# Attention with two heads on 64 partitions, and their score products as 64-row matmuls in pairs

## The chip, the cores and the metric

One core of one Trainium2 chip. The metric is the device time of one execution in microseconds (us), median over the runs. The core has five engines: TensorE (PE; its weight loads are listed apart as PEld), VectorE (DVE), ScalarE (ACT), GpSimd (POOL) and SyncE (SP), which issues most DMAs.

## The reference

Cross attention with 16 heads of 8 columns, then a feed-forward stage of 16 experts, of which each row uses 2, and a shared one. x is 4 x 512 rows of 128; the context has 154 rows for each of the 4 batches.

```python
# attention
q = (layernorm(x) @ Wq.T + bq), k = (ctx @ Wk.T + bk), v = (ctx @ Wv.T + bv)    # 16 heads of 8
scores = jnp.einsum('bhqd,bhkd->bhqk', q, k) / jnp.sqrt(8)
scores = jnp.where(mask == 0, -jnp.inf, scores)          # mask: 512 x 154, keys past a length
out = jnp.einsum('bhqk,bhkd->bhqd', softmax(scores), v)
x = x + out @ Wo.T + bo
# experts: the two largest of layernorm(x) @ Wg, their softmax as gates
h = silu(xf @ W1[e] + b1[e]) * (xf @ W11[e] + b11[e])
y = y + (h @ W2[e] + b2[e]) * gates[:, e, None]
z = silu(xf @ Ws1 + bs1) * (xf @ Ws11 + bs11) @ Ws2 + bs2
x = x + y + z
```

## The kernel before

The attention runs over 4 batches `b` of 512 queries, and in each over 4 groups `g` of 4 heads; a group counted through is `m`. Every engine has its program written out by hand in one order, and engines wait for each other by counting semaphores (`reach` waits for a count). The work of three groups is interleaved: in group `g`'s turn TensorE multiplies its transposed scores, takes the row maxima's products of group `g + 1`, and projects keys and queries of group `g + 2`.

*Operands.* Queries and keys are held as fp32r in a stack of rows. For each group, `qs` and `ks` hold on partitions 0 to 95 three blocks of 32 rows (4 heads of 8): one high, one low part and one high, so that one product gives high x high, low x high and high x low. The projections `queries` and `keys` (L1060, L1054) write each block's rows at once, since the weights are stacked by `stacked` (L1411). ScalarE copies (`q_hi` L911, `k_hi` L905), and VectorE subtracts (`q_stack` L537, `key_stack` L530). Partitions 96 to 99 of `qs` take the negated row maximum of each head. GpSimd's `key_stacks` (L785) makes four copies of `ks`, one for each head, by multiplying with a mask of rows `C_SELM` and adding `C_SELO`, a one on the row of this head's maximum; `ksl` holds the last 26 keys of the four heads side by side.

*Row maxima.* `score_rows(b, m, q)` (L1073) handles a quarter `q` of 128 queries. For each of two pairs of heads `a` it multiplies the mask (bf16, 128 rows, identity as weights, L1081) into bank `KS_ + a` and adds the product of 96 rows (L1082): 2 heads x 154 keys = 308 columns. VectorE's `row_max` (L544) reduces each bank into `mpad`. The bank comes free by `max_done`. `turn_max` (L1085) transposes `mpad`, and ScalarE's `q_max_rows` (L917) copies the maxima onto `qs`.

*Transposed scores.* `scores(b, m, t)` (L1097): t = 0 is the last 26 keys of all four heads (mask of 32 rows, L1103, then a product with `ksl`), t = 1 to 4 the first 128 keys of one head each (mask L1108 and product L1110, 512 columns, 128 rows), into the banks `ST_` and `ST_ + 1` in turn. ScalarE's `exponent` (L922) takes the exponential of each and frees the bank by `exp_done`. `weighted` (L1112) multiplies them with the values: t = 0 over the full width (L1120), t = 1 to 4 in four strips of 32 columns (L1124). `outputs` (L936) copies the sums.

Between these, TensorE carries the work of the batch before: `turn_batch`, `project`, `turn_normed`, `logits`, `rank_rows`; `values` stands in the fourth group. VectorE picks the experts and counts slots, and GpSimd sends rows. Behind the attention come the shared expert and 48 tiles of the experts; the change doesn't touch them.

## Time and profile before

| | before |
|---|---|
| median of 3 runs | 367.12 us (363.63 to 368.58) |
| profiled execution | 364.32 us |
| its span in the trace | 362.5 us |
| mean granted TensorE clock | 0.959 |
| PE busy | 295.1 us (81%) |
| PEld busy | 213.2 us (59%) |
| DVE busy | 213.5 us (59%) |
| ACT busy | 160.7 us (44%) |
| POOL busy | 125.7 us (35%) |

The profiled execution is one of its own; the span is the part of it between the first and the last record. Busy is the share of the span in which an engine has a record open. The records of matmuls overlap, because they are pipelined, and their ends are modelled; the distance between two starts tells more of what one costs. Idle time is shown in brackets with the engine and the line that ended it.

### The profile page before, as it was taken

To read this page: it belongs to the slowest core of one execution; us is meant where nothing else is said; L and a number is where in the kernel's file an instruction comes from. 1 tells how busy PE (TensorE), PEld (TensorE's weight loads), DVE (VectorE), ACT (ScalarE), POOL (GpSimd) and SP (SyncE) were. 2 spreads that over 40 slices of the span, in tenths; PEclk is the share of its full clock that TensorE was granted. 3 is DMA by queue.
4 is the path that set the end of the run, shared out by engine and by line. 5 is a ranking of instruction groups with operands and counts; after the bars stand their busy time and mean duration, and the time that the engine had idled before them with its cause. 6 is when DMAs were issued, how large, how long until landed. Compare 5 with 4: busy or idle time off the path is not lost.

```text
span 362.5 us, 6285 instructions
## 1 busy us (share of the span) xinstructions
PE 295.1 (81%) x1866; PEld 213.2 (59%) x1882; DVE 213.5 (59%) x714; ACT 160.7 (44%) x319; POOL 125.7 (35%) x204
## 2 busy tenths in 40 slices
PE   0157998999998999989959888588799999999910
PEld 0045555556564565645635567476798898988800
DVE  7857756654847777567842686463355445535505
ACT  1322664456855557635644562522144434334300
POOL 0443232222122235352560007162045455555540
PEclk9999999999999999999996999699999999999965
DMA  8990000000000000000010001025377687787237
GB/s 277 343 400 22 2 0 1 2 0 4 0 0 2 0 4 22 24 15 2 13 47 2 0 1 47 15 70 169 86 208 207 209 254 213 216 234 195 80 88 298
DMA packets 22177, 34.15 MB, mean 94 GB/s; under 512 B 2944, under 2 KB 11872, under 8 KB 22016
## 3 DMA queue, kind: packets, MB, share of 16 engines
q1 hardware_dynamic: 19584, 28.46, 25.9%
q0 software_dynamic: 2560, 5.28, 4.2%
q8 instruction: 17, 0.28, 0.3%
q14 instruction: 16, 0.13, 0.1%
HBM read 24.21 MB, written 9.52 MB: 93 GB/s over the span
## 4 chain that ended last, share of the span: by engine, by line
PE 63%; DVE 17%; ACT 5%; issue 5%; DMA 3%; another core or an unknown queue 3%; SPq 1%; POOL 1%; POOLq 0%; DVEq 0%; ACTq 0%
PE ps L1340 7%; DVE mpad L548 6%; PE ps L1334 6%; PE ps L1352 5%; PE ps L1110 5%; PE ps L1081 4%; PE ps L1124 4%; PE ps L1082 4%; PE ps L1041 4%; PE ps L1043 3%; PE ps L1120 3%; PE ps L1267 3%; PE ps L1042 3%; PE ps L1094 3%
## 5 line engine op out<-in xcount | busy, mean ns | idle before, releaser
L548 DVE TENSOR_REDUCE mpad<-ps 128x2 f32<-128x308 f32 x128 | 55.3, 472 | 39.6 <-PE ps L1082 35.5
L862 POOL DMA_INDIRECT result_rows<-yo,dest x48 | 45.9, 956 | 55.8 <-DVE yo L764 46.0
L790 POOL TENSOR_SCALAR ks<-k_stack,cst 128x160 fp32r<-128x160 f32 x64 | 29.8, 479 | 100.4 <-DVE k_stack L533 100.4
L927 ACT ACTIVATE pf<-ps 128x512 f32<-128x512 f32 x80 | 46.4, 597 | 20.4 <-PE ps L1124 10.7
L755 DVE SCALAR_TENSOR_TENSOR e_h<-ps,wu,e_s 128x128 f32<-128x128 f32 x96 | 29.1, 345 | 38.6 <-PE ps L1340 33.9
L1028 ACT ACTIVATE e_s<-ps,wu 128x128 f32<-128x128 f32 x96 | 28.8, 368 | 50.1 <-PE ps L1334 49.0
L828 POOL DMA_INDIRECT slot_rows<-xr,slot x32 | 31.2, 976 | 47.7 <-DVE slot L457 39.2
L1082 PE MATMUL ps<-ks,qs 96*128 96x308 f32 x128 | 46.2, 416 | 0.0
L1081 PE MATMUL ps<-mq_b,identb 128*128 128x308 bf16 x128 | 38.8, 308 | 5.7 <-DVE mpad L548 3.5
L1110 PE MATMUL ps<-qs,ks 128*128 128x512 f32 x64 | 37.5, 588 | 2.2 <-ACT pf L927 0.9
L1081 PEld LDWEIGHTS ps<-mq_b,identb 128*128 128x128 bf16 x128 | 12.5, 98 | 34.2 <-issue 27.4
L1352 PE MATMUL ps<-wd,e_h 128*128 x192 | 32.5, 292 | 0.0
L1340 PE MATMUL ps<-x_t,wu 128*128 128x128 f32 x192 | 30.2, 280 | 2.1 <-DVE e_h L755 1.7
L1334 PE MATMUL ps<-x_t,wu 128*128 128x128 f32 x192 | 29.4, 276 | 2.1 <-ACT x_t L1020 1.3
L1340 PEld LDWEIGHTS ps<-x_t,wu 128*128 128x128 f32 x192 | 25.2, 192 | 3.8 <-DVE e_h L755 3.8
L1334 PEld LDWEIGHTS ps<-x_t,wu 128*128 128x128 f32 x192 | 25.3, 192 | 2.5 <-issue 2.5
L914 ACT ACTIVATE q_part<-ps,mbq,cst 128x512 fp32r<-128x512 f32 x16 | 12.4, 777 | 31.4 <-PE ps L1043 31.4
L1082 PEld LDWEIGHTS ps<-ks,qs 96*128 96x128 f32 x128 | 26.0, 204 | 0.0
L1352 PEld LDWEIGHTS ps<-wd,e_h 128*128 128x128 f32 x192 | 25.2, 191 | 1.4 <-issue 0.2
L994 ACT ACTIVATE f_s<-ps,vec 128x512 f32<-128x512 f32 x16 | 10.9, 687 | 27.5 <-PE ps L1043 18.2
L683 DVE SCALAR_TENSOR_TENSOR f_h<-ps,vec,f_s 128x512 f32<-128x512 f32 x16 | 11.9, 746 | 15.0 <-ACT f_s L994 8.3
L764 DVE TENSOR_SCALAR yo<-ps,gate 128x128 f32<-128x128 f32 x48 | 16.6, 345 | 5.3 <-PE ps L1352 4.4
(196 smaller groups left out, 578.4 us busy)
## 6 DMA issues: line engine op xcount, KB each, us to landing
wu<-w_up SPq DMA_DIRECT2D x48, 258.0 KB
slot_rows<-zero SPq DMA_DIRECT2D x1, 3120.0 KB, 18.6
xg<-slot_rows SPq DMA_DIRECT2D x12, 260.0 KB
wd<-w_down SPq DMA_DIRECT2D x1, 2048.0 KB, 11.7
xo<-result_rows SPq DMA_DIRECT2D x4, 512.0 KB, 5.4
xs<-x SPq DMA_DIRECT2D x1, 1024.0 KB, 4.9
out<-xs SPq DMA_DIRECT2D x4, 256.0 KB, 2.3
w_raw<-w_shared SPq DMA_DIRECT2D x2, 384.0 KB, 6.6
```

Of the source, the lines that this page charges most:

```text
L548: dve.tensor_reduce(mpad[:, m % 2, q, 96 + 2 * a:98 + 2 * a], ps[:, KS_ + a, 0:2 * SK].rearrange("p (c k) -> p c k", c=2), AX.X, ALU.max, ...
L755: dve.scalar_tensor_tensor(out=e_h[:, n % RH, cols], in0=ps[:, B_ + n % 2, cols], scalar=wu[:, n % RW, 2 * H + 2 + c:2 * H + 3 + c], in1=e ...
L790: pool.tensor_scalar(ks[:, HG * (m % 4) + j, :], k_stack[:, m % 2, :], cst[:, C_SELM + j:C_SELM + j + 1], cst[:, C_SELO + j:C_SELO + j + 1 ...
L828: pool.indirect_dma_start(out=slot_dram[:, :], out_offset=bass.IndirectOffsetOnAxis(ap=slot[:, k, t:t + 1], axis=0), in_=xr[k][:, t, :], i ...
L862: pool.indirect_dma_start(out=result_dram[:, :], out_offset=bass.IndirectOffsetOnAxis(ap=dest[:, n:n + 1], axis=0), in_=yo[:, n % 4, :], i ...
L927: act.activation(pf[:, n % RP, :], ps[:, ST_ + n % 2, :], ACT.Exp, scale=DK ** -0.5).then_inc(exp_done, 1)
L1081: pe.matmul(o, identb[:, :], mq_b[:, q:q + 1, :].to_broadcast([P, 2, SK]), start=True, stop=False)
L1082: pe.matmul(o, qs[0:96, m % 4, P * q:P * q + P], ks[0:96, h:h + 2, 0:SK], start=False, stop=True).then_inc(smax_mm, 1)
L1110: pe.matmul(o, lhs, qs[:, g, :], start=False, stop=True).then_inc(st_mm, 1)
L1334: last = pe.matmul(ps[:, A_ + n % 2, P * c:P * c + P], wu[:, n % RW, P * c:P * c + P], rows, start=True, stop=True)
L1340: last = pe.matmul(ps[:, B_ + n % 2, P * c:P * c + P], wu[:, n % RW, H + P * c:H + P * c + P], rows, start=True, stop=True)
L1352: last = pe.matmul(o, e_h[:, n % RH, P * c:P * c + P], wd[:, bass.ds(e, 1), D * c:D * c + D].rearrange("p a n -> p (a n)"), start=False, s ...
```

## The change

The rows are laid out anew. Instead of four heads on 96 partitions and four maxima on 96 to 99, each half of 64 partitions now holds two heads: two rows for their maxima, then 3 x 2 x 8 = 48 rows of data (`stacked`, `stacked_bias` and `constants` make that layout). A product of a pair of heads, or of one head, therefore needs the 64 rows of its half only.

In `score_rows` both masks are multiplied first, and then the two products, each with 64 rows of another half, into the two banks. `scores` is split into `last_scores` (t = 0, as before) and `pair_scores`, which does two heads, one of each half, with two masks and then two products. `ORDER` tells `weighted` which head stands where. TensorE's order is changed with it: one pair at the place of t = 2, one between quarters 2 and 3; t = 1 is no longer done in the turn of the group before. ScalarE takes the exponentials in an order that goes with it. The maxima are copied in two pieces of 2 rows instead of one of 32. GpSimd makes two stacks instead of four, and `ksl` by a multiply with `C_HALF`.

The diff, without some unchanged lines:

```diff
@@ -29,6 +29,8 @@
...
 NG, HG = 4, 4
+HALF = P // 2
+ORDER = (0, 2, 1, 3)
 NE, H = 16, 256
@@ -48,6 +50,7 @@
...
 C_SELM = 130
+C_HALF = 132
 C_SELO = 134
@@ -167,6 +170,8 @@
...
 
+        ksl = sa("ksl", [P, NG, HG, 32], F32R)
+
         setup = ExitStack()
@@ -180,7 +185,7 @@
...
         k_part, k_stack = sa("k_part", [P, 2, SKP], F32R), sa("k_stack", [P, 2, SKP])
-        ks, ksl = sa("ks", [P, NH, SKP], F32R), sa("ksl", [P, NG, HG, 32], F32R)
+        ks = sa("ks", [P, 2 * NG, SKP], F32R)
         v_all = sa("v_all", [P, 2, D])
@@ -529,7 +534,7 @@
...
                 reach(dve, k_part_done, b, 4, m + 1)
-                reach(dve, ks_done, b, 16, 4 * m - 4)
+                reach(dve, ks_done, b, 8, 2 * m - 2)
                 dve.scalar_tensor_tensor(out=k_stack[:, m % 2, :], in0=ps[:, Q_, 0:SKP],
@@ -545,7 +550,7 @@
...
                     reach(dve, smax_mm, b, 32, 8 * m + 2 * q + a + 1)
-                    dve.tensor_reduce(mpad[:, m % 2, q, 96 + 2 * a:98 + 2 * a],
+                    dve.tensor_reduce(mpad[:, m % 2, q, HALF * a:HALF * a + 2],
                                       ps[:, KS_ + a, 0:2 * SK].rearrange("p (c k) -> p c k", c=2),
@@ -786,14 +791,17 @@
...
                 reach(pool, st_mm, b, 20, 5 * m + 5 - 20)
-                for j in range(HG):
-                    pool.tensor_scalar(ks[:, HG * (m % 4) + j, :], k_stack[:, m % 2, :],
-                                       cst[:, C_SELM + j:C_SELM + j + 1],
-                                       cst[:, C_SELO + j:C_SELO + j + 1], ALU.mult, ALU.add).then_inc(ks_done, 1)
-
-                reach(pool, ks_done, b, 16, 4 * m + 4)
-                pool.tensor_copy(ksl[:, m % 4, :, :],
-                                 ks[:, HG * (m % 4):HG * (m % 4) + HG, P:SKP].bitcast(F32)).then_inc(ksl_done, 1)
+                u = 2 * (m % 4)
+                for i in range(2):
+                    pool.tensor_scalar(ks[:, u + i, :], k_stack[:, m % 2, :], cst[:, C_SELM + i:C_SELM + i + 1],
+                                       cst[:, C_SELO + i:C_SELO + i + 1], ALU.mult, ALU.add).then_inc(ks_done, 1)
+
+                reach(pool, ks_done, b, 8, 2 * m + 2)
+                full = [P, 2, 2, 32]
+                pool.tensor_tensor(ksl[:, m % 4, :, :].rearrange("p (a i) k -> p a i k", a=2),
+                                   ks[:, u:u + 2, P:SKP].bitcast(F32).unsqueeze(1).to_broadcast(full),
+                                   cst[:, C_HALF:C_HALF + 2].unsqueeze(2).unsqueeze(3).to_broadcast(full),
+                                   ALU.mult).then_inc(ksl_done, 1)
 
@@ -917,7 +925,10 @@
...
                 reach(act, mt_mm, b, 4, m + 1)
-                act.activation(qs[96:128, m % 4, :], ps[96:128, M_, :], ACT.Copy).then_inc(qmax_done, 1)
+                for a in range(2):
+                    rows = slice(HALF * a, HALF * a + 2)
+                    last = act.activation(qs[rows, m % 4, :], ps[rows, M_, :], ACT.Copy)
+                last.then_inc(qmax_done, 1)
 
@@ -948,26 +959,26 @@
...
                     exponent(b, g, 0)
-                    exponent(b, g, 1)
                     if g == 0 and b >= 2:
                         gate_exp(b - 2)
+                    if g or b:
+                        outputs(b, g - 1)
+                    exponent(b, g, 1)
+                    exponent(b, g, 2)
                     if next2:
                         k_hi(b, g + 2)
-                    if g or b:
-                        outputs(b, g - 1)
                     if g == 1 and b:
                         turned_outputs(b, -1)
-                    exponent(b, g, 2)
                     if g == 1 and not last:
...
                     exponent(b, g, 3)
+                    exponent(b, g, 4)
                     if g == 2 and b:
...
                         q_max_rows(b, g + 1)
-                    exponent(b, g, 4)
                     if g == 3 and last:
@@ -1073,13 +1084,15 @@
...
                 reach(pe, qs_done, b, 4, m + 1)
-                reach(pe, ks_done, b, 16, 4 * m + 4)
+                reach(pe, ks_done, b, 8, 2 * m + 2)
+                o = [ps[:, KS_ + a, 0:2 * SK].rearrange("p (c k) -> p c k", c=2) for a in range(2)]
                 for a in range(2):
                     reach(pe, max_done, b, 32, 8 * m + 2 * q + a - 1)
-                    o = ps[:, KS_ + a, 0:2 * SK].rearrange("p (c k) -> p c k", c=2)
-                    h = HG * (m % 4) + 2 * a
-                    pe.matmul(o, identb[:, :], mq_b[:, q:q + 1, :].to_broadcast([P, 2, SK]), start=True, stop=False)
-                    pe.matmul(o, qs[0:96, m % 4, P * q:P * q + P], ks[0:96, h:h + 2, 0:SK],
+                    pe.matmul(o[a], identb[:, :], mq_b[:, q:q + 1, :].to_broadcast([P, 2, SK]), start=True, stop=False)
+                u = 2 * (m % 4)
+                for a in range(2):
+                    half = slice(HALF * a, HALF * a + HALF)
+                    pe.matmul(o[a], qs[half, m % 4, P * q:P * q + P], ks[half, u:u + 2, 0:SK],
                               start=False, stop=True).then_inc(smax_mm, 1)
@@ -1094,20 +1107,26 @@
...
 
-            def scores(b, m, t):
-
-                n, g = 5 * m + t, m % 4
+            def last_scores(b, m):
+
+                n, g = 5 * m, m % 4
                 reach(pe, exp_done, b, 20, n - 1)
                 o = ps[:, ST_ + n % 2, :]
-                if t == 0:
-                    pe.matmul(o, repb[:, :, :], mkl_b[:, :], start=True, stop=False)
-                    reach(pe, qmax_done, b, 4, m + 1)
-                    reach(pe, ksl_done, b, 4, m + 1)
-                    lhs = ksl[:, g, :, :]
-                else:
-                    pe.matmul(o, identb[:, :], mk_b[:, :], start=True, stop=False)
-                    lhs = ks[:, HG * g + t - 1, 0:P]
-                pe.matmul(o, lhs, qs[:, g, :], start=False, stop=True).then_inc(st_mm, 1)
+                pe.matmul(o, repb[:, :, :], mkl_b[:, :], start=True, stop=False)
+                reach(pe, qmax_done, b, 4, m + 1)
+                reach(pe, ksl_done, b, 4, m + 1)
+                pe.matmul(o, ksl[:, g, :, :], qs[:, g, :], start=False, stop=True).then_inc(st_mm, 1)
+
+            def pair_scores(b, m, i):
+
+                n, g = 5 * m + 1 + 2 * i, m % 4
+                o = [ps[:, ST_ + (n + a) % 2, :] for a in range(2)]
+                for a in range(2):
+                    reach(pe, exp_done, b, 20, n + a - 1)
+                    pe.matmul(o[a], identb[:, :], mk_b[:, :], start=True, stop=False)
+                for a in range(2):
+                    half = slice(HALF * a, HALF * a + HALF)
+                    pe.matmul(o[a], ks[half, 2 * g + i, 0:P], qs[half, g, :], start=False, stop=True).then_inc(st_mm, 1)
 
@@ -1120,7 +1139,7 @@
...
                 else:
-                    j = t - 1
+                    j = ORDER[t - 1]
                     last = pe.matmul(ps[32 * j:32 * j + 32, O_, :], vx[:, HG * g + j, :], pf[:, n % RP, :],
@@ -1188,7 +1207,7 @@
...
                     next1, next2 = not last or g + 1 < NG, not last or g + 2 < NG
-                    scores(b, g, 2)
+                    pair_scores(b, g, 0)
                     if next2:
@@ -1199,14 +1218,13 @@
...
                         turn_batch(b, -1)
-                    scores(b, g, 3)
                     if next1:
                         score_rows(b, g + 1, 2)
+                    pair_scores(b, g, 1)
                     if g == 1 and b:
...
                         turn_normed(b, -1)
-                    scores(b, g, 4)
                     if next1:
@@ -1219,8 +1237,7 @@
...
                     if next1:
-                        scores(b, g + 1, 0)
-                        scores(b, g + 1, 1)
+                        last_scores(b, g + 1)
                     for t in range(1, 5):
@@ -1244,8 +1261,7 @@
...
             pe.wait_ge(xlo_done, B)
-            scores(0, 0, 0)
-            scores(0, 0, 1)
+            last_scores(0, 0)
             score_rows(0, 1, 0)
@@ -1378,11 +1394,14 @@
...
     c[:, C_ID:C_ID + P] = np.eye(P)
-    c[:, C_MQ] = p // 32 == 1
-    c[:, C_MK] = p // 32 == 2
-    for j in range(HG):
-        c[:, C_SELM + j] = (p < 96) & ((p % 32) // DK == j)
-        c[:, C_SELO + j] = p == 96 + j
+    row = p % HALF - 2
+    data = (row >= 0) & (row < 6 * DK)
+    c[:, C_MQ] = data & (row // DK % 3 == 1)
+    c[:, C_MK] = data & (row // DK % 3 == 2)
+    for i in range(2):
+        c[:, C_SELM + i] = data & (row // (3 * DK) == i)
+        c[:, C_SELO + i] = p % HALF == i
+        c[:, C_HALF + i] = p // HALF == i
     c[:, C_EPS] = EPS
@@ -1410,10 +1429,16 @@
...
 
-        return np.tile(np.asarray(w).T.reshape(D, NG, 1, 32), (1, 1, 4, 1)).reshape(D, NG * P)
+        w = np.asarray(w).T.reshape(D, NG, 2, 2, 1, DK)
+        rows = np.zeros((D, NG, 2, HALF), w.dtype)
+        rows[..., 2:2 + 6 * DK] = np.tile(w, (1, 1, 1, 1, 3, 1)).reshape(D, NG, 2, 6 * DK)
+        return rows.reshape(D, NG * P)
 
     def stacked_bias(v):
-        return np.tile(np.asarray(v).reshape(NG, 1, 32), (1, 4, 1)).reshape(NG, P).T
+        v = np.asarray(v).reshape(NG, 2, 2, 1, DK)
+        rows = np.zeros((NG, 2, HALF), v.dtype)
+        rows[..., 2:2 + 6 * DK] = np.tile(v, (1, 1, 1, 3, 1)).reshape(NG, 2, 6 * DK)
+        return rows.reshape(NG, P).T
 
...
 

```

TensorE in the turn of the second group of the first batch, from the scores that follow a call of score rows down to quarter 2, before (`mk_b` and `mq_b` are the masks, `ks` and `qs` keys and queries, `c_hi` and `c_lo` the context, x2 means two such in a row):

```order
L1108 MATMUL ps<-mk_b,identb 128x512
L1110 MATMUL ps<-qs,ks 128x512
L1041 MATMUL ps<-c_hi,wk_hi 128x160
L1042 MATMUL ps<-c_lo,wk_hi 128x160
L1043 MATMUL ps<-c_hi,wk_lo 128x160
L1081 MATMUL ps<-mq_b,identb 128x308
L1082 MATMUL ps<-ks,qs 128x308
L1081 MATMUL ps<-mq_b,identb 128x308
L1082 MATMUL ps<-ks,qs 128x308
L1108 MATMUL ps<-mk_b,identb 128x512
L1110 MATMUL ps<-qs,ks 128x512
```

The same place after the change:

```order
L1126 MATMUL ps<-mk_b,identb 128x512 x2
L1129 MATMUL ps<-qs,ks 128x512 x2
L1052 MATMUL ps<-c_hi,wk_hi 128x160
L1053 MATMUL ps<-c_lo,wk_hi 128x160
L1054 MATMUL ps<-c_hi,wk_lo 128x160
L1091 MATMUL ps<-mq_b,identb 128x308 x2
L1095 MATMUL ps<-ks,qs 128x308 x2
L1091 MATMUL ps<-mq_b,identb 128x308 x2
L1095 MATMUL ps<-ks,qs 128x308 x2
L1126 MATMUL ps<-mk_b,identb 128x512 x2
L1129 MATMUL ps<-qs,ks 128x512 x2
```

Masks and products no longer alternate but come two by two, and quarters 1 and 2 follow each other with no score between them.

ScalarE in the turn of one group, before (`pf` the exponentials, `k_part` and `q_part` the copies of keys and queries, `o_s` the outputs, `qs` the maxima):

```order
L927 ACTIVATE pf<-ps 128x512 x3
L908 ACTIVATE k_part<-ps,mbk,cst 128x160
L939 ACTIVATE o_s<-ps 128x512
L927 ACTIVATE pf<-ps 128x512 x2
L914 ACTIVATE q_part<-ps,mbq,cst 128x512
L920 ACTIVATE qs<-ps 32x512
```

And after:

```order
L938 ACTIVATE pf<-ps 128x512
L950 ACTIVATE o_s<-ps 128x512
L938 ACTIVATE pf<-ps 128x512 x2
L916 ACTIVATE k_part<-ps,mbk,cst 128x160
L938 ACTIVATE pf<-ps 128x512 x2
L922 ACTIVATE q_part<-ps,mbq,cst 128x512
L930 ACTIVATE qs<-ps 2x512 x2
```

The last exponential of a group (before, the first of the x3) now stands ahead of the query copy, the outputs ahead of the second exponential, and the maxima take two copies.

## Rows read from the trace of the kernel before

In rows of a timeline the numbers at the front are the start and the length in us; x4 at the end means that many instructions. In rows by form the numbers behind the bar are the busy time in us and the mean of one in ns, then the idle time before them.

**Rows 1.** The page: busy time, share of the span and instructions of each engine.

```profile
PE 295.1 (81%) x1866; PEld 213.2 (59%) x1882; DVE 213.5 (59%) x714; ACT 160.7 (44%) x319; POOL 125.7 (35%) x204
```

**Rows 2.** Busy time by stretch: length, PE, PEld, DVE, ACT, POOL, clock, DMA.

```profile
35.95:190.86 154.91, 143.22 (x818) 84.79 (x833) 103.09 (x317) 90.82 (x156) 54.14 (x121) 1.00 0.03 8
```

**Rows 3.** Waits of TensorE in 35.95:190.86: total us, times, longest us.

```profile
PE ps L1094 <- DVE mpad L548: 3.8, 5, 2.5
PE ps L1081 <- DVE mpad L548: 3.5, 6, 0.9
PE ps L1110 <- ACT pf L927: 0.9, 1, 0.9
...
PEld ps L1094 <- DVE mpad L548: 11.2, 16, 2.7
```

**Rows 4.** Groups of instructions by line and form, TensorE.

```profile
L1082 PE MATMUL ps<-ks,qs 96*128 96x308 f32 x128 | 46.2, 416 | 0.0
L1081 PE MATMUL ps<-mq_b,identb 128*128 128x308 bf16 x128 | 38.8, 308 | 5.7 <-DVE mpad L548 3.5 <-issue 1.2 <-DVE qs L540 0.8
L1110 PE MATMUL ps<-qs,ks 128*128 128x512 f32 x64 | 37.5, 588 | 2.2 <-ACT pf L927 0.9 <-issue 0.7 <-DVE mpad L548 0.7
...
L1110 PE MATMUL ps<-qs,ksl 128*128 128x512 f32 x16 | 8.3, 520 | 0.4 <-ACT qs L920 0.4
```

**Rows 5.** Timeline of TensorE's matmuls in one group of the first batch.

```profile
52.69 1.02 PE L1120 MATMUL ps<-pf,vl 128*128 128x512 f32 x2
53.55 0.60 PE L1136 MATMUL ps<-cst,o_s 128*128 128x128 f32 x4
54.08 0.38 PE L1103 MATMUL ps<-mkl_b,repb 32*128 32x512 bf16 x1
54.39 0.50 PE L1110 MATMUL ps<-qs,ksl 128*128 128x512 f32 x1
54.74 0.39 PE L1108 MATMUL ps<-mk_b,identb 128*128 128x512 bf16 x1
54.78 0.58 PE L1110 MATMUL ps<-qs,ks 128*128 128x512 f32 x1
55.29 1.06 PE L1124 MATMUL ps<-pf,vx 128*32 128x512 f32 x8
56.28 0.30 PE L1081 MATMUL ps<-mq_b,identb 128*128 128x308 bf16 x1
56.32 0.41 PE L1082 MATMUL ps<-ks,qs 96*128 96x308 f32 x1
56.58 0.31 PE L1081 MATMUL ps<-mq_b,identb 128*128 128x308 bf16 x1
...
56.91 0.58 PE L1110 MATMUL ps<-qs,ks 128*128 128x512 f32 x1
57.33 0.24 PE L1041 MATMUL ps<-c_hi,wk_hi 128*128 128x160 f32 x1
```

**Rows 6.** The same timeline, later in the group.

```profile
59.74 0.29 PE L1081 MATMUL ps<-mq_b,identb 128*128 128x308 bf16 x1 [0.91 <-DVE mpad L548]
...
61.42 0.40 PE L1041 MATMUL ps<-x_hi,wq_hi 128*128 128x512 f32 x1
61.66 0.40 PE L1042 MATMUL ps<-x_lo,wq_hi 128*128 128x512 f32 x1
...
63.58 0.60 PE L1136 MATMUL ps<-cst,o_s 128*128 128x128 f32 x4
```

**Rows 7.** Timeline of VectorE in the same group.

```profile
56.77 0.86 DVE L548 TENSOR_REDUCE mpad<-ps 128x2 f32<-128x308 f32 x2 [2.00 <-PE ps L1082]
```

**Rows 8.** Timeline of ScalarE in this group.

```profile
53.10 0.59 ACT L920 ACTIVATE qs<-ps 32x512 fp32r<-32x512 f32 x1
```

**Rows 9.** Timeline of TensorE at the first product of the first group.

```profile
37.26 0.50 PE L1110 MATMUL ps<-qs,ksl 128*128 128x512 f32 x1 [0.36 <-ACT qs L920]
```

**Rows 10.** Timeline of GpSimd in the same group.

```profile
60.38 1.84 POOL L790 TENSOR_SCALAR ks<-k_stack,cst 128x160 fp32r<-128x160 f32 x4 [6.74 <-DVE k_stack L533]
```

## The prediction

> **What bounds the kernel now.** I read the shares of the engines first. TensorE is busy for 81% of the span, VectorE for 59% and ScalarE for 44% [rows 1]. Nearly all that the change touches lies between the first turning of the row maxima (L1094) at 35.95 us and the last at 190.86 us; a short prologue stands before it. In this stretch TensorE shows 143 us of work in 155 us at a granted clock of 1.00, its upper level of 2.4 GHz [rows 2]. The waits say the same: what TensorE waits for VectorE's maxima there is 3.8 + 3.5 us, and for ScalarE's exponentials 0.9 us [rows 3] (its weight loads show some 11 us more in front of the turning of the maxima, but they are loads that may start ahead of their matmul, not time lost on the array). So TensorE's own sequence sets the end. A microsecond added to its sequence comes out nearly whole, and one removed comes back only as far as VectorE's maxima are ready in time. The stage behind the attention starts from its results and is untouched, so a shift passes through.
>
> A busy share can't price a matmul, because records overlap. I take prices from the distances between starts. The score-row code issues 128 mask and 128 product matmuls of 308 columns, the score code 64 products of 512 columns with a mask ahead of each and 16 of the last keys [rows 4]. Some masks' records are missing, as the one ahead of 56.91 in rows 5. Starts in one group [rows 5]: mask and product of 308 columns take 0.30 us (56.28 to 56.58), so 0.15 each. A product of 512 columns takes 0.24 us (61.42 to 61.66, [rows 6]). Its mask starts 0.04 us ahead of it (54.74, 54.78), so mask and product of 512 take 57.33 - 56.91 + 0.04 = 0.46 us, and the mask 0.22.
>
> **The change, part by part.** (1) *Products in pairs.* 64 calls of the score rows and 32 pairs of scores replace two products by two of 64 rows each that may run at the same time. If they do, one stream per pair goes: 64 x 0.15 + 32 x 0.24 = **-17.3 us**. That two matmuls on separate parts of the array do run together, the trace shows for columns: eight passes of 512 in four strips of 32 columns take 55.29 to 56.28, 0.99 us, where two full-width passes take 52.69 to 53.55, 0.86 us [rows 5].
>
> (2) *Switches of the array's shape.* In a row of matmuls of one shape, the next starts 0.16 us before the record of the last ends: 61.66 against 61.42 + 0.40 [rows 6], or 53.55 against 52.69 + 1.02 [rows 5]. At four places of each group the shape changes, and each time the next starts only 0.07 us before that end: 54.08 against 53.55 + 0.60 (into the 32-row mask L1103), 54.39 against 54.08 + 0.38 (out of it), 55.29 against 54.78 + 0.58 (into the strips), 56.28 against 55.29 + 1.06 (out) [rows 5]. So a switch costs 0.09 us, in four kinds alike. The 96-row product is no such switch: 56.32 stands inside the mask begun at 56.28. The change makes the products 64-row matmuls between 128-row masks, so every pair is entered and left by a switch: 2 x 96 x 0.09 = **+17.3 us**. The Trainium skill, "TensorEngine Tiling (Array Packing)", under "Tiling Modes", Key Properties, says that changing the tiling mode drains the engine, while changing only the tile does not; the trace agrees with 0.09 us for 32 rows and 32 columns, and no row shows it for 64.
>
> (3) *Weights behind a switch.* Where nothing switches, the product's weights load under the mask's stream. Behind the 32-row mask they don't: the 128-row product at 54.39 lasts 0.50 us where a 512-column one lasts 0.40, and it holds the next off for 0.35 us (to 54.74) instead of 0.24 [rows 5, 6]. That is 0.11 us for 128 columns of weights. In the change each pair of products comes behind a switch. If both halves load together, that is 96 x 0.11 = **+10.6 us**; if the loads hide after all, 0; if one follows the other, 21.2. I take 10.6: the four strips at 55.29 show no four loads in a row, since the whole group of them costs only 0.13 us more than the full-width pair, of which 0.09 is the switch.
>
> Per call: score rows 0.30 + 0.15 + 0.18 + 0.11 = 0.74 instead of 0.60 us; a pair of scores 0.44 + 0.24 + 0.18 + 0.11 = 0.97 instead of 0.92 us. Together 64 x 0.14 + 32 x 0.05 = **+10.6 us**.
>
> (4) *The order around the maxima.* Both masks now stand before both products, so no product of a quarter of queries starts before both maxima of the last quarter are taken. And quarters 1 and 2 now stand next to each other. From the end of a quarter's stream it takes 0.16 us to the end of its record, 0.04 us to VectorE (56.77 after 56.32 + 0.41), and 0.86 us for two reductions [rows 5, 7], then about 0.05 us back: 1.1 us, where the second mask would otherwise start after 0.24 us. The wait is some 0.87 us. In eight of the fifteen groups with such rows, values, rank rows or turned outputs stand between the two quarters and fill it; in seven (three of the first batch, two of the second, one in each later) only the switch does: 6.1 us. The same groups waited already, behind the score that stood there (0.91 us at 59.74, [rows 6]; 3.5 us in all [rows 3]). Net I take **+3 us**, bounds 0 and 6. Behind the waiting mask stand all of TensorE's later matmuls, and ScalarE's exponentials wait for those.
>
> (5) *ScalarE.* Two copies of 2x512 replace one of 32x512 that takes 0.59 us [rows 8]. No row shows a copy of 2 partitions; its 512 columns are the same, so I price it at 0.59 too (bounds: nothing and 0.59): 16 x 0.59 = 9.4 us on an engine with 91 us of work in 155 [rows 2]. The copy ended at 53.69 and the product that needs it began at 54.39 [rows 5, 8], so 0.70 us of cover take it in; without that cover it would cost up to 0.6 us in each group. At the first group there is none (0.36 us of waiting at 37.26, [rows 9]): **+0.6 us**. The outputs' copy moves ahead of the second exponential, and the last exponential ahead of the query copy; both banks are read before TensorE's masks come back to them, more than one call of score rows later, so I put these at nothing; were that cover gone, one copy of 0.6 us would show in each group.
>
> (6) *GpSimd.* Two key stacks of 0.46 us replace four (1.84 us together), and a multiply of 128 columns replaces a cast [rows 10]. The four end at 62.22 and the cast right behind, while their first reader stands one period (10 us) behind 56.28. Hidden before and after: 0 us.
>
> Sum: 10.6 + 3 + 0.6 = 14.2 us. Against the profiled execution's own 364.3 us (a span of 362.5 and 1.8 around it) that is 378.5; that execution is 2.8 us below the median of the runs, 367.1, so I forecast **381 us**, 3.8% slower.
>
> **The rivals.** *A, the other sign: the 64-row products need no switch.* The 96-row product changes rows without one [rows 5], and perhaps 64 rows do too. Then the weights load under the masks, and parts 2 and 3 fall away: -17.3, +3.6 for parts 4 and 5, and some 2 us given back where VectorE, with 103 us of work in 155 [rows 2], is now late: about 355 us. It decides if the next mask starts 0.16 and not 0.07 us before the products' end. Against it speak the four switches, the same to 0.01 us. The Trainium skill, "TensorE: Matmul & The Clock Gate", Part 3, gives matmuls packed by rows a start only some 4 ns after each other and lets weights for other rows load under running ones; by that rule taken alone, the time would be this rival's.
>
> *B, the loads hide, the switches don't.* Streams saved and switches cancel, and 3.6 us stay: 371 us, within 2%. For it speaks that the 32-row switch is one single place; against it, that its product shows the 0.11 us in all groups alike (a mean of 520 ns over sixteen [rows 4]).
>
> *C, the halves don't help each other.* If the loads follow one another, 10.6 us more: 392. If the streams do, 17.3 more: 398. For it: no row shows two row halves together. Against it: the strips of columns do overlap.
>
> **How the numbers follow.** My forecast's mechanism gets 0.59 (its own range 375 to 389, by the bounds of part 4 and 0.01 us in each switch), A 0.12 (350 to 359), B 0.17 (367 to 374), C 0.12 (390 to 400). From 367 to 392 lie the first, B and half of C, 0.82. About 2% is what a measurement can tell from no change, that is 360 to 374.5 us. Faster: A, 0.12. Same: B and a little of the forecast, 0.19. Slower: the rest, 0.69.
>
> **What would show it.** Right, if between the second mask and the first 64-row product, and again behind the products, starts stand 0.07 us before the last record's end; if two products start within 0.01 us of each other; if the first product of a pair shows about 0.1 us more than the 0.41 of now; if a plain group takes 11 us where it takes 10.0 (53.55 to 63.58, [rows 5, 6]), with a wait for the maxima at the second mask of quarter 2. The forecast is wrong if masks and products run on without the extra 0.09 us, if the second product starts a whole stream behind the first, or if the waits for VectorE grow by more than 6 us, which would mean that the order and not the array sets the time.

## The result and the profile after

| | before | after |
|---|---|---|
| median | 365.8 us (10 runs) | 390.9 us (10 runs) |
| ratio, with its 95% interval | | 1.067 (1.061 to 1.072) |
| profiled execution, its span | 364.3, 362.5 us | 394.8, 393.0 us |

The change makes the kernel 6.7% slower, 24.4 us on 365.8. Forecast were 381 us and 3.8% slower. Medians are of all executions and the ratio is of the fast ones alone, those within 1.5% of the fastest of their kernel, so 24.4 us is a little less than the 25.1 between the medians; the profiled execution of the change, 394.8 us at a mean granted clock of 0.927, is not among the fast ones.

The page of the changed kernel: busy time and share, and the clock that TensorE was granted, in tenths, in 40 slices.

```profile
PE 320.7 (82%) x1866; PEld 208.6 (53%) x1882; DVE 216.1 (55%) x714; ACT 169.3 (43%) x335; POOL 113.2 (29%) x172
...
PEclk9999569999999599995899899989999999999985
```

TensorE has 26 us more of records than in [rows 1], VectorE 2.6 us more, GpSimd 12.5 us less. The second row holds what I had not reckoned with: 5 and 6 tenths in slices 5 and 6, and 5 again in 14 and in 19.

The first and last turning of the maxima in the changed kernel (minimum, median and maximum of one in ns, then first and last start), and the busy time of two stretches as in [rows 2]:

```profile
L1107 PE MATMUL ps<-cst,mpad x64: 272/273/421, 38.7 to 224.8; 128*128 128x128 f32 x64
```

```profile
38.00:56.00 18.00, 15.61 (x43) 6.92 (x44) 8.27 (x17) 7.55 (x12) 2.08 (x7) 0.53 0.00 1
66.00:127.00 61.00, 56.73 (x300) 27.24 (x304) 33.26 (x93) 34.97 (x61) 9.21 (x26) 1.00 0.00 1
```

The stretch of [rows 2] took 154.9 us before; its counterpart takes 186 us, 31 us longer. It also starts 2.7 us later (38.66 instead of 35.95), and what stands behind it took 3 us less in this execution, so that the span grew by 30.5. The loss lies in the attention and its prologue. From 38 to 56 us the granted clock was 0.53 in the mean, so nearly all at 1.2 GHz; in the 61 us from 66 on it was 1.00, 2.4 GHz.

What the change does to TensorE is best seen at full clock. The timeline of its matmuls in the changed kernel, the place of [rows 5, 6]:

```profile
56.33 1.06 PE L1143 MATMUL ps<-pf,vx 128*32 128x512 f32 x8
57.33 0.44 PE L1091 MATMUL ps<-mq_b,identb 128*128 128x308 bf16 x2
57.69 0.41 PE L1095 MATMUL ps<-ks,qs 64*128 64x308 f32 x2
58.03 0.61 PE L1126 MATMUL ps<-mk_b,identb 128*128 128x512 bf16 x2
58.57 0.50 PE L1129 MATMUL ps<-qs,ks 64*128 64x512 f32 x2
59.00 0.34 PE L1052 MATMUL ps<-c_hi,wk_hi 128*128 128x160 f32 x1
59.18 0.27 PE L1053 MATMUL ps<-c_lo,wk_hi 128*128 128x160 f32 x1
...
60.84 0.60 PE L1091 MATMUL ps<-mq_b,identb 128*128 128x308 bf16 x2 [0.66 <-DVE mpad L553]
...
63.05 0.41 PE L1095 MATMUL ps<-ks,qs 64*128 64x308 f32 x2
63.38 0.50 PE L1052 MATMUL ps<-x_hi,wq_hi 128*128 128x512 f32 x1
63.72 0.39 PE L1053 MATMUL ps<-x_lo,wq_hi 128*128 128x512 f32 x1
63.95 0.39 PE L1054 MATMUL ps<-x_hi,wq_lo 128*128 128x512 f32 x1
64.41 0.66 PE L1107 MATMUL ps<-cst,mpad 128*128 128x128 f32 x4
```

- Two products of one pair take 0.41 us together (57.69, x2), as long as one took alone [rows 5]: they do run at the same time.
- Each switch of the array's shape is there: 57.69 stands 0.08 us before the masks' end at 57.77, and 58.03 stands 0.07 before 57.69 + 0.41. Without a switch it is 0.16.
- A call of score rows takes 58.03 - 57.33 = 0.70 us instead of 0.60. A pair of scores takes 59.00 - 58.03 = 0.97 instead of 0.92. The products of the pair last 0.50 us, where projections of as many columns last 0.40 [rows 6]: their weights load in the open, with no other matmul running over the load. The score rows' products still last 0.41, as before; by the starts 0.07 us is left for their load (0.70 less 0.30, 0.15 and 0.18).
- The first fp32r product behind a leaving switch loads its weights in the open too: 59.00 to 59.18, 0.18 us, where 57.33 and 57.41 stood 0.08 apart before, and 63.38 to 63.72, 0.34 us, where [rows 6] have 0.24. My sum did not have this. The row of before, right behind the last of [rows 5]:

```profile
57.41 0.28 PE L1042 MATMUL ps<-c_lo,wk_hi 128*128 128x160 f32 x1
```

- The plain group from 64.41 to 75.39, all at a granted clock of 1.00, takes 10.98 us, where the group of [rows 5, 6] takes 10.0. That is the 11 us that the prediction named, and 0.66 us of waiting for the maxima stands ahead of quarter 2 (60.84).

The waits of VectorE for the score rows, in the kernel before and in the changed one (total us, times, longest):

```profile
DVE mpad L548 <- PE ps L1082: 35.5, 33, 2.5
```

```profile
DVE mpad L553 <- PE ps L1095: 66.7, 54, 3.6
```

VectorE waits 31 us longer for products than before, and some of that is the low clock of this execution. TensorE's own waits for the maxima did not grow: 7.0 us in the stretch, where it had 8.0 (3.8, 3.5 and 0.7). TensorE is late, not VectorE.

### The profile page after: what moved, and what is told of

It is laid out like the page before. It is cut to its first block, busy times and chain, and to the rows that moved or that the text cites. A ratio compares the mean times of both kernels' runs of the same rounds, so it can differ in the third digit from the quotient of the medians.

```text
span 393.0 us, 6269 instructions
## 1 busy us (share of the span) xinstructions
PE 320.7 (82%) x1866; PEld 208.6 (53%) x1882; DVE 216.1 (55%) x714; ACT 169.3 (43%) x335; POOL 113.2 (29%) x172
## 4 chain that ended last, share of the span: by engine, by line
PE 70%; DVE 10%; issue 6%; ACT 6%; DMA 3%; another core or an unknown queue 3%; SPq 1%; POOL 1%; POOLq 0%; DVEq 0%; ACTq 0%
PE ps L1091 7%; PE ps L1356 6%; PE ps L1095 6%; PE ps L1350 5%; PE ps L1368 5%; PE ps L1052 5%; PE ps L1126 4%; DVE mpad L553 4%; PE ps L1129 4%; PE ps L1139 4%; PE ps L1143 4%; PE ps L1054 3%; PE ps L1053 3%; PE ps L1283 3%; PE ps L1107 3%
## 5 line engine op out<-in xcount | busy, mean ns | idle before, releaser
L553 DVE TENSOR_REDUCE mpad<-ps 128x2 f32<-128x308 f32 x128 | 55.4, 473 | 67.2 <-PE ps L1095 66.7
L938 ACT ACTIVATE pf<-ps 128x512 f32<-128x512 f32 x80 | 44.3, 595 | 66.8 <-PE ps L1129 57.0
L796 POOL TENSOR_SCALAR ks<-k_stack,cst 128x160 fp32r<-128x160 f32 x32 | 15.1, 480 | 140.9 <-DVE k_stack L538 140.9
L1091 PE MATMUL ps<-mq_b,identb 128*128 128x308 bf16 x128 | 33.7, 331 | 7.9 <-DVE mpad L553 4.9
L1095 PE MATMUL ps<-ks,qs 64*128 64x308 f32 x128 | 28.9, 447 | 0.0
L1091 PEld LDWEIGHTS ps<-mq_b,identb 128*128 128x128 bf16 x128 | 9.9, 104 | 29.5 <-issue 25.1
L1126 PE MATMUL ps<-mk_b,identb 128*128 128x512 bf16 x48 | 18.1, 428 | 5.8 <-ACT pf L938 2.8
L1005 ACT ACTIVATE f_s<-ps,vec 128x512 f32<-128x512 f32 x16 | 10.9, 687 | 27.6 <-PE ps L1054 18.2
L1095 PEld LDWEIGHTS ps<-ks,qs 64*128 64x128 f32 x128 | 13.2, 203 | 17.2 <-issue 15.4
L930 ACT ACTIVATE qs<-ps 2x512 fp32r<-2x512 f32 x32 | 18.8, 587 | 6.5 <-PE ps L1107 6.0
```

The costliest lines, as they stand in the source:

```text
L553: dve.tensor_reduce(mpad[:, m % 2, q, HALF * a:HALF * a + 2], ps[:, KS_ + a, 0:2 * SK].rearrange("p (c k) -> p c k", c=2), AX.X, ALU.max, ...
L938: act.activation(pf[:, n % RP, :], ps[:, ST_ + n % 2, :], ACT.Exp, scale=DK ** -0.5).then_inc(exp_done, 1)
L1091: pe.matmul(o[a], identb[:, :], mq_b[:, q:q + 1, :].to_broadcast([P, 2, SK]), start=True, stop=False)
L1095: pe.matmul(o[a], qs[half, m % 4, P * q:P * q + P], ks[half, u:u + 2, 0:SK], start=False, stop=True).then_inc(smax_mm, 1)
L1126: pe.matmul(o[a], identb[:, :], mk_b[:, :], start=True, stop=False)
```

## The experiments

Each ran beside the kernel before on one chip, and ratios are to that. The kernel before took 365.8 us beside the change, 364.9 beside e1 to e4, 365.0 beside e6 to e9 and 368.1 beside e10 and e11, so medians of different rows can't be subtracted to the microsecond. The ratios of e10 and e11 rest on three executions of the kernel before, and their intervals are wide.

| run | what | median us | ratio (95%) |
|---|---|---|---|
| the change | | 390.9 | 1.067 (1.061 to 1.072) |
| e1_order_only | before, new order, 96-row and 128-row products | 369.4 | 1.012 (1.008 to 1.016) |
| e11_masks_first | before, only both masks ahead of both products | 370.2 | 1.017 (1.008 to 1.027) |
| e7_two_copies | before, a second copy of the maxima | 366.6 | 1.006 (1.002 to 1.010) |
| e9_score_pairs_only | the change, score rows with 128 rows | 377.5 | 1.034 (1.026 to 1.041) |
| e2_no_pairs | 64-row products, none in a pair | 450.7 | 1.239 (1.227 to 1.251) |
| e3_keys_between | the change, keys between quarters 1 and 2 | 385.9 | 1.064 (1.055 to 1.073) |
| e6_prologue_fill | the change, 12 spare matmuls | 386.4 | 1.050 (1.046 to 1.054) |
| e10_keys_and_fill | both, with 20 spare matmuls | 382.5 | 1.051 (1.037 to 1.065) |
| e4_merged | the change, 26 switches in and out fewer | 397.1 | 1.091 (1.084 to 1.098) |
| e8_inside | the change, keys and queries between masks and products | 401.3 | 1.103 (1.101 to 1.106) |

### Is it the order or the array?

The order alone, put on the kernel before:

```diff
-                for a in range(2):
-                    (wait for max_done; mask a; product a)
+                for a in range(2):
+                    (wait for max_done; mask a)
+                for a in range(2):
+                    pe.matmul(o[a], qs[0:96, ...], ks[0:96, h:h + 2, 0:SK], ...)
```

with the turn of a group on TensorE and ScalarE as in the change.

> The kernel before with the new order alone: both masks ahead of both products, quarters 1 and 2 next to each other, one pair at the place of t = 2, ScalarE's order as in the change. Products keep their 96 and 128 rows, so the array is not switched for them. If the switches carry the loss (my theory), only the waits of part 4 are left: about +3 us to the kernel before, 366 to 372. If the order carries it (rival), most of the 25 us: 385 or more. The change came out some 11 us above my sum; if the waits were sized too small, this run shows it as 375 to 380.

369.4 us, 1.2% more: 4.4 us of the 24.4. So the order is not what costs most; the layout in halves is. Then which part of the order? Only the lines of the diff above were kept:

> The kernel before with one thing changed: in score rows both masks come ahead of both products. Nothing else of the order moves. The order as a whole cost 1.2% (4.4 us). If the neighbourhood of quarters 1 and 2 carries that (part 4 gave it 0.87 us in seven groups), this run costs 1 to 2 us, from second masks that wait for the second maximum. If the masks' order carries it, 4 us.

1.7%, with an interval (0.8 to 2.7%) that holds the whole order's 1.2%: the two are not told apart. The traces agree. From the first turning of the maxima to the last it is 154.9 us before, 159.9 with the whole order and 160.8 with the masks alone. So the masks' place accounts for the order's loss, and quarters 1 and 2, to whose neighbourhood I had given the wait, need not be neighbours for it. TensorE's timeline in this kernel:

```profile
48.21 0.44 PE L1080 MATMUL ps<-mq_b,identb 128*128 128x308 bf16 x2
...
50.18 0.39 PE L1109 MATMUL ps<-mk_b,identb 128*128 128x512 bf16 x1
50.22 0.59 PE L1111 MATMUL ps<-qs,ks 128*128 128x512 f32 x1
50.86 0.60 PE L1080 MATMUL ps<-mq_b,identb 128*128 128x308 bf16 x2
```

Two masks that wait for nothing take 0.44 us. Behind a quarter whose maxima are still being taken they take 0.60, and the first starts late as well: 50.86 - 50.18 = 0.68 us after a mask and product that take 0.46. Both products stand behind the later mask, so VectorE gets nothing new until that one's bank is free.

The second copy on ScalarE, alone on the kernel before:

```diff
+                act.activation(spare[96:128, :], ps[96:128, M_, :], ACT.Copy)
                 act.activation(qs[96:128, m % 4, :], ps[96:128, M_, :], ACT.Copy).then_inc(qmax_done, 1)
```

> The kernel before with a second copy of the maxima (32x512, into a tile nobody reads) ahead of the real one. That is the 0.59 us that the change adds on ScalarE, alone. Part 5 of the prediction: 0.6 us at the first group, hidden elsewhere: within 1 us of the kernel before. Rival: ScalarE is late in each group, up to 16 x 0.59 = 9.4 us more.

0.6%, 2.2 us (0.7 to 3.8): the interval starts just above the 0.6 I gave it, and 9.4 is out. By the traces four groups, the 1st, 2nd, 7th and 11th, take 0.4 to 0.5 us longer each, and the others about 0.1 or less. In the changed kernel a copy of 2 rows lasts as long as one of 32:

```profile
L930 ACT ACTIVATE qs<-ps 2x512 fp32r<-2x512 f32 x32 | 18.8, 587 | 6.5 <-PE ps L1107 6.0
```

### What the halves cost

The new layout in the old order: each 64-row product right behind its mask, none beside another.

```diff
-                    pe.matmul(o[a], identb[:, :], mq_b[...], start=True, stop=False)
-                for a in range(2):
+                    pe.matmul(o, identb[:, :], mq_b[...], start=True, stop=False)
                     pe.matmul(o[a], qs[half, ...], ks[half, u:u + 2, 0:SK], ...)
```

> The new layout with 64-row products, but in the order of before: each mask is followed by its product, so nothing runs in a pair and each product is entered and left by a switch. If a switch costs 0.09 us and the weights behind it 0.11, each of the 128 products of 308 columns and the 64 of 512 costs 0.29 us more: 192 x 0.29 = 56 us, less what waits take in, 405 to 422 us. If 64 rows need no switch (rival), 366 to 370. If the order is what costs (rival), below the changed kernel's 391.

450.7 us, above the range I gave. The switches of 64-row products are real, and dear. Its timeline at full clock:

```profile
68.37 0.39 PE L1120 MATMUL ps<-mk_b,identb 128*128 128x512 bf16 x1
68.69 0.49 PE L1122 MATMUL ps<-qs,ks 64*128 64x512 f32 x1
69.11 0.30 PE L1093 MATMUL ps<-mq_b,identb 128*128 128x308 bf16 x1
69.34 0.41 PE L1094 MATMUL ps<-ks,qs 64*128 64x308 f32 x1
69.68 0.30 PE L1093 MATMUL ps<-mq_b,identb 128*128 128x308 bf16 x1
```

Mask and product of 512 take 0.74 us instead of 0.46, those of 308 take 0.57 instead of 0.30: 0.28 us for two switches and an open load, as priced (0.29). But 192 x 0.28 is 54 us, and the kernel lost 86. The clock can hold the rest: behind the first group it was granted 0.85 in the mean.

```profile
57.78:257.29 199.51, 195.25 (x736) 99.82 (x748) 94.87 (x277) 86.04 (x150) 34.13 (x78) 0.85 0.01 4
```

A mean of 0.85 between levels of 0.5 and 1 is 30% of 199.5 us at the lower one, and up to 30 us of loss by this estimate. In those 199.5 us TensorE shows 195 us of records, and its clock fell all the same. No run separates the two parts.

Then the halves for the transposed scores only. Four key stacks, each zero outside its head, let the score rows keep 128-row products:

```diff
-                    pe.matmul(o[a], qs[half, m % 4, P * q:P * q + P], ks[half, u:u + 2, 0:SK],
+                    pe.matmul(o[a], qs[:, m % 4, P * q:P * q + P], ks[:, h:h + 2, 0:SK],
```

> The change with four key stacks again, each zero outside its own head, so that score rows use full 128-row products with no switch, and only the transposed scores go in 64-row pairs. To the order alone (369.4 us) come 32 x 0.05 us for the pairs, 0.1 us for the keys' weights behind a pair in 16 groups and the second copy on ScalarE: 372 to 375 us. So nearly all of the rest of the loss would lie in the score rows. If pairs of scores are the costly ones (rival), 380 or more.

377.5 us, above the range I gave: 2.2% above the order alone, 8 us, where pairs, keys' weights and the copy make some 5. From here to the change it is another 3.3%, 12 us, for 64 calls of score rows. The traces show where the other 3 of the 8 us are. The first group of this kernel (from its first turning of the maxima to its second), and below it the whole stretch of the groups in the kernel with the order alone:

```profile
36.98:49.34 12.36, 10.75 (x36) 6.05 (x37) 6.84 (x14) 5.60 (x9) 2.84 (x9) 0.59 0.00 1
```

```profile
36.24:183.15 146.91, 135.37 (x770) 84.21 (x784) 96.03 (x291) 83.28 (x146) 45.95 (x111) 1.00 0.02 5
```

The granted clock was 0.59 in the first group of the one, and 1.00 from end to end in the other. That group took 12.36 us here and 8.65 with the order alone, 3.7 us more; plain groups differ little (10.45 and 10.41 us for the third).

### Is the clock a cause?

```diff
             score_rows(0, 0, 3)
+            fill(6)
             turn_max(0, 0)
             pe.wait_ge(xlo_done, B)
+            fill(6)
```

`fill` multiplies masks of 512 columns into bank `T_`, which nobody reads at that time.

> The changed kernel with 12 spare mask matmuls of 512 columns into a bank that nobody reads, six ahead of the first turning of the maxima and six ahead of the first last-keys product, where TensorE waits 1.5 and 0.9 us anyway. In the changed kernel and in its variants the clock stayed at, or fell back to, 1.2 GHz through the first group (13.3 to 14.0 us long, against 7.6 before and 8.7 with the order alone). If that clock is a part of the loss, the first group falls to 9 to 10 us and the kernel to 386 or so, 4 to 5 us less than the change. If not, the fillers cost up to 2 us.

By the ratios, twelve matmuls that compute nothing make the changed kernel faster: 1.050 (1.046 to 1.054) against 1.067 (1.061 to 1.072), 6 us. But that ratio rests on three of its six executions (381.3 to 383.9 us; the others took 388.8 to 393.0), and by the medians of all, 386.4 on 365.0 against 390.9 on 365.8, it is some 4 us. What the trace shows is the direction: in the profiled execution, which took 393.0 us, the first group took 11.9 us instead of 14.0, not the 9 to 10 I had expected, and the early fall of the clock lasted 7 us instead of 17. It fell again between 115 and 140 us, as it did in the profiled execution of the change. So part of the loss is the clock at the start; its size, 4 to 6 us, is not sharp.

The wait between quarters 1 and 2, filled with the keys:

```diff
-                    if next2:
-                        keys(b, g + 2)
                     if next1:
                         score_rows(b, g + 1, 1)
+                    if next2:
+                        keys(b, g + 2)
```

> The changed kernel with the keys' three products (0.36 us) moved from ahead of quarter 1 to between quarters 1 and 2. If the wait of the second mask for the maxima (part 4) is real, they fill 0.36 us of it in seven groups: 2.5 us less than the changed kernel, 388 or so; a full fill in all groups gives 5 us less. If that wait is nothing, no difference.

385.9 us, with an interval (1.055 to 1.073) that overlaps the change's: the times alone don't show a gain. The traces do: the fifth, sixth and seventh group, at a granted clock of 1.00 in both kernels, take 10.30, 11.30 and 11.68 us where the change takes 10.70, 11.69 and 12.10. That is 0.4 us each, what the keys' products take. So in the changed kernel there is a wait between quarters 1 and 2, and they fill it. Both together:

> The changed kernel with the keys between quarters 1 and 2 and with 20 spare mask matmuls of 512 columns in the prologue (8 ahead of the first turning of the maxima, 8 ahead of the first last-keys product, 4 behind the first score rows of the second group). The keys gave 3 to 5 us, fewer spare matmuls gave 4 to 5. If both causes (the wait and the low clock in the first group) are separate parts of the loss, they add up: 380 to 383 us, and the first group falls from 13.3 us to 10 or less. What then remains, some 15 to 18 us over before, is array work of the pairs: switches and open loads. If the clock still falls back in the first group, 386.

382.5 us, in the range; but its ratio, 1.051 (1.037 to 1.065), isn't told apart from either alone, nor from the change. The traces tell it better. The first group's ends with the keys moved alone:

```profile
50.18 0.63 PE L1053 MATMUL ps<-x_lo,wq_hi 128*128 128x512 f32 x1
50.60 0.63 PE L1054 MATMUL ps<-x_hi,wq_lo 128*128 128x512 f32 x1
```

and with the spare matmuls too:

```profile
40.59 1.06 PE L1107 MATMUL ps<-cst,mpad 128*128 128x128 f32 x4
...
50.82 0.40 PE L1053 MATMUL ps<-x_lo,wq_hi 128*128 128x512 f32 x1
51.06 0.40 PE L1054 MATMUL ps<-x_hi,wq_lo 128*128 128x512 f32 x1
51.51 0.66 PE L1107 MATMUL ps<-cst,mpad 128*128 128x128 f32 x4
```

The same products stand 0.42 us apart in the first and 0.24 in the second: 1.2 GHz against 2.4. The first group took 13.3 us there (from 37.70 on), 10.9 here, although 12 spare matmuls of some 2.9 us run in it (I had expected 10 or less). The row of the granted clock does not show this. It says 1.00 for the first group with the keys moved alone:

```profile
37.70:51.00 13.30, 12.23 (x35) 5.57 (x37) 6.94 (x14) 5.71 (x9) 2.00 (x7) 1.00 0.00 0
```

The kernel before does the same in its prologue, where the window from 20 to 35.95 us has a granted clock of 1.00 too and yet:

```profile
31.82 0.63 PE L1042 MATMUL ps<-x_lo,wq_hi 128*128 128x512 f32 x1
32.25 0.60 PE L1043 MATMUL ps<-x_hi,wq_lo 128*128 128x512 f32 x1
```

0.43 us apart. So for the first group I go by the starts. By them it ran at the slow pace, wholly or for the most part, in every kernel in halves without spare matmuls; the granted clock shows it only in the change (0.50) and in the run with pairs of scores only (0.59), and says 1.00 in the four others (e2, e3, e4, e8).

### Two attempts to repair the change

Where score rows stand beside a pair of scores, all masks first and then all products, so that they share the switches:

```diff
+            def rows_and_pair(b, m, q, n_, i):
+                rows_masks(b, m, q)
+                pair_masks(b, n_, i)
+                rows_products(m, q)
+                pair_products(n_, i)
```

> The changed kernel with fewer switches: where a call of score rows stands next to a pair of scores (quarter 2 in 15 groups, quarter 0 in 11), all four masks come first and then all four 64-row products. That is 26 times one entering and one leaving switch and one exposed load less: 26 x 0.29 = 7.5 us less than the changed kernel, 383 us. If the switches are not what costs, 391 or above, since VectorE gets its maxima 0.44 us later.

397.1 us, 6 us more by the medians and 9 by the ratios, instead of 7.5 less. On the array the saving is there. A call of score rows merged with a pair of scores takes 68.95 - 67.59 = 1.36 us at full clock, where the change takes 59.00 - 57.33 = 1.67:

```profile
67.59 0.44 PE L1103 MATMUL ps<-mq_b,identb 128*128 128x308 bf16 x2
...
68.95 0.34 PE L1052 MATMUL ps<-c_hi,wk_hi 128*128 128x160 f32 x1
```

So 0.31 us less per place, as priced (0.29), and the kernel is slower still: what it lost must be waits. And the fp32r projections behind the masks, so that no weights load in the open behind a switch:

```diff
-                        score_rows(b, g + 1, 3)
-                    if next2:
-                        queries(b, g + 2)
+                        score_rows(b, g + 1, 3, (lambda b=b, g=g: queries(b, g + 2)) if next2 else None)
```

> The changed kernel with the keys' three products between masks and products of quarter 1, and the queries' three between masks and products of quarter 3. Then no fp32r product stands right behind a leaving switch, where its weights load in the open for about 0.1 us (59.00 to 59.18 instead of 0.08, 63.38 to 63.72 instead of 0.24): 32 x 0.1 = 3.2 us less than the change, 387 to 388. Against it, VectorE gets quarter 3's maxima 0.72 us later, which could cost up to 16 x 0.7 = 11 us: then above 391.

401.3 us, 10 us more by the medians and 13 by the ratios. Both put work between masks and products of the score rows, and both are worse. VectorE waits for the score rows 72.4 us in the merged kernel and 74.3 in this one, where it waited 66.7 in the change. And now TensorE waits for the maxima in turn, from the first turning to the last, in the merged kernel and in this one:

```profile
PE ps L1103 <- DVE mpad L553: 12.6, 21, 1.4
```

```profile
PE ps L1109 <- DVE mpad L553: 14.6, 15, 1.0
PE ps L1091 <- DVE mpad L553: 6.6, 10, 1.0
```

That is 12.6 and 21.2 us, where the change waits 7.0: 6 and 14 us more, close to what the two kernels lost. In the second kernel's timeline one sees where it goes:

```profile
73.40 0.44 PE L1091 MATMUL ps<-mq_b,identb 128*128 128x308 bf16 x2
73.57 0.50 PE L1052 MATMUL ps<-x_hi,wq_hi 128*128 128x512 f32 x1
73.91 0.40 PE L1053 MATMUL ps<-x_lo,wq_hi 128*128 128x512 f32 x1
74.14 0.40 PE L1054 MATMUL ps<-x_hi,wq_lo 128*128 128x512 f32 x1
74.47 0.41 PE L1097 MATMUL ps<-ks,qs 64*128 64x308 f32 x2
75.83 0.66 PE L1109 MATMUL ps<-cst,mpad 128*128 128x128 f32 x4 [0.96 <-DVE mpad L553]
```

Before, the queries' three products ran while VectorE took the last maxima. Now they run ahead of the product that VectorE waits for, and the turning of the maxima waits 0.96 us. The open load is gone, as meant: two masks and the first query product take 0.51 us (73.40 to 73.91), no more than their streams of 0.15, 0.15 and 0.24. So here too the array was faster and the kernel slower. No version came near the kernel before. One that does the masks in 64-row halves, too, and so needs no switch between mask and product, wasn't tried.

## Why the prediction was right, and where it was too small

The side was right, and 390.9 lies in the whole range, 367 to 392. But it lies outside the mechanism's own range, 375 to 389, and inside the whole one only by the strip that was rival C's, and C did not happen. That it fell inside is luck. (By the bounds named there, 3 us from part 4 and 2 from the switches, the mechanism's own range would even be 376 to 386.) The change was to add 14 us and added 24. Step by step:

- **Part 1, products in pairs: right.** Two take the time of one (0.41 us, x2).
- **Part 2, switches: right.** 0.08 and 0.07 us before the last record's end, for 64 rows as for 32. Rival A, no switch, is out by the run without pairs, at 450.7 us. The Trainium skill, "TensorEngine Tiling (Array Packing)", under "Tiling Modes", Key Properties, says that changing the tiling mode drains the engine. These rows agree for 64 rows too, and put it at 0.09 us.
- **Part 3, weights behind a switch: about right in size, and one place missed.** The two halves load together, in 0.11 us in a pair of scores and 0.07 in the score rows, whose products don't show the 0.1 us more that I had named as a sign (so rival C is out, and B, since the load is open). But a load stands open behind the *leaving* switch as well if an fp32r product comes next: 0.1 us for the keys and 0.1 for the queries of a group, 14 to 15 groups, 3 us that were in no term.
- **Per call:** score rows 0.70 us instead of my 0.74, pairs 0.97 as said. 64 x 0.10 + 32 x 0.05 = 8 us, where I had 10.6. With the missed place, 11.
- **Part 4, order: about right in size, wrong in where it arises.** 4.4 us (2.8 to 6.0) against 3. Both masks ahead of both products cost as much with quarters 1 and 2 apart. In the changed kernel the wait between those two is real as well: 0.4 us in groups where the keys fill it.
- **Part 5, ScalarE: too small.** 2.2 us (0.7 to 3.8) against 0.6. I had cover for a plain group only. Of the four groups that lost 0.4 to 0.5 us, three hold loads of ScalarE's function tables (1.28 us each). But the second group holds none, and the fifteenth holds two and lost nothing, so the cause is open.
- **Part 6, GpSimd: right**, as far as the traces show; no run tests it alone.
- **The step that failed** is the first one: I read a granted clock of 1.00 in [rows 2] and took it as given. The changed sequence didn't keep it. Its first group takes 14.0 us, where it took 7.6 before and 8.65 with the order alone, while a plain group takes the 11 us forecast. Filling the prologue gives back some 4 to 6 us of the 24.4.

Together: 11 + 4.4 + 2.2 + 4 to 6 = 22 to 24 of 24.4 us. The parts come from different runs, with intervals of 1 to 2 us each and a clock term that is looser still, so the agreement is not closer than that and partly luck. The lengths of groups, from one turning of the maxima to the next in the profiled executions, show the same without the noise of the times:

| us | first group | third group | fourth group |
|---|---|---|---|
| before | 7.59 | 10.04 | 9.99 |
| e1_order_only | 8.65 | 10.41 | 10.05 |
| e9_score_pairs_only | 12.36 | 10.45 | 10.11 |
| the change | 14.03 | 10.98 | 10.70 |

The third and fourth ran at full clock in all four. There the layout in halves costs 0.6 us over the order alone, and nearly all of it comes with the score rows' halves (0.5 to 0.6 over e9). Were all fifteen groups alike, that would make 8 to 9 us, so by this estimate most of the 12 us between e9 and the change is array. What stays open: why the clock falls back later in the attention in some executions (twice for 10 us in the profiled one of the change, not at all between 52 and 205 us in that of e10), and what share of the median that has.

## What to carry to other kernels

Packing two half-height products into the array saves one stream and costs two changes of the array's shape and open weight loads behind them; here 0.15 us against 0.25, or 0.24 against 0.29. By these prices it pays only where several packed matmuls follow each other with no full-height one between, and the merged kernel shows that even then the order can take more than the array gives. Price it from starts in the trace, with a place where the shape already changes (the 32-row mask and the strips showed all of it ahead of time). And where two engines hand two banks back and forth, look at what stands between a bank's release and the product that fills it: the two attempts to repair saved array time there and lost 6 to 13 us.

## What the runs showed of the hardware

- A change of shape costs 0.09 us for 64 rows as for 32 rows and 32 columns; 96 rows are no change against 128 (56.28 and 56.32 in [rows 5]). Weights of 128 fp32r columns behind it cost 0.07 to 0.11 us once, for both halves of a pair.
- TensorE's granted clock was 0.85 in the mean in a stretch that its records cover to 195.3 of 199.5 us (e2). Spare matmuls in waits of the prologue shortened the first group from 14.0 to 11.9 us (e6).
- The row of the granted clock can say 1.00 while 512-column products start 0.42 us apart instead of 0.24 (e3, 37.70 to 51.00 us). The distance between starts is the surer sign.
- ScalarE takes 587 ns to copy 2 partitions of 512 columns, and 589 for 32 ([rows 8]).
